# New loads, larger key copies and another order of the first steps in a cross-attention block

## The chip, the cores and the metric

The kernel runs on one core of a Trainium2 chip. The metric is the device time of one execution in microseconds (us), of which the median over several runs is given. A profile of one execution shows where its time goes.

## What is computed

The reference is one transformer block with cross-attention, all in float32:

```python
xq, ctx = layer_norm(x, qn_w, qn_b), layer_norm(context, cn_w, cn_b)
q = (xq @ q_w).reshape(B, N, H, D)
k, v = split((ctx @ kv_w).reshape(B, M, 2, H, D))
attn = einsum('bnhd,bmhd->bhnm', q, k) * D ** -0.5
attn = softmax(where(xa_mask[:, None], -max, attn))
x = x + einsum('bhnm,bmhd->bnhd', attn, v).reshape(B, N, C) @ proj_w + proj_b
h = layer_norm(x, n2_w, n2_b)
return x + gelu(h @ fc1_w + fc1_b) @ fc2_w + fc2_b
```

There are B = 16 batches of N = 256 rows, M = 64 rows of context, C = 128 columns, H = 16 heads of D = 8, and 512 hidden columns.

## The kernel before

Each of the five engines has its own list of instructions, written out by hand, and semaphores tie them together. SP (SyncE) issues nearly all DMAs; it takes them in the order of its list, and a wait holds up all that is behind it. GpSimd (POOL) also issues four small loads.

**Prologue.** Loads of context `cs`, inputs `xs` in three groups (8, 8 and 16 tiles of 128 rows), norm vectors `vec`, the identity `ident`, masks `mkw` and `mktw`, and weights `w` in two parts. ScalarE spreads an identity of 64 rows into `km` (twice) and `rsel` (L466). VectorE takes the statistics of the context (L698), folds the norm's weights into the projections (`wk`, `wq`, `wv`, L717 to L731), and takes the statistics of `xs` tile by tile (`x_stats`), for all 32 tiles. TensorE transposes the context (`context_transposed`), makes the keys of eight batches at a time (`keys`), the values of four batches at a time (`values`, four times, each into the bank `t_bank[n % 2]`, copied by ScalarE in `v_copied`), and transposes and projects the rows of the first batches (`x_transposed`, `project_q`).

**Keys and queries in slots.** A float32 product is made from two parts, high and low. SP copies the parts of keys and queries into groups of partitions within SBUF: `key_slots(n)` makes four copies for the keys of four batches (`ks<-khl`, L272), `slots(b)` five for the queries of batch b (`qm<-qhl` L281 for the maximum, four `qs<-qhl` L284 for the scores), and `copy_mask` copies the mask (`qm<-maskt`, L207). GpSimd spreads the keys over heads: `k_for_max` (`km`, L368) and `k_slots` (`kbd`, L376), and the values: `prepare_v` (`vbd`, L392).

**Steps.** Step i works on three batches at once, in order on TensorE:
- `scores(i, k)` for k = 0 to 3: the products `qs,kbd` and `qm,rsel`, which ScalarE turns into exponentials `pt` (`exps`, L569);
- `max_transposed(i + 1)`: the negative maxima `mc` of the next batch (L962), which ScalarE copies into `qm` (`mct_copied`);
- `scores_for_max(i + 2, k)`: products `km,qm` whose maximum VectorE takes (`maxima`, L751);
- `x_transposed(i + 3)` and `project_q(i + 3)`: the queries of batch i + 3, copied by ScalarE (`q_high`, L506) and VectorE (`q_low`, L743, which subtracts the high part);
- `numerator(i - 1)`, `denominator(i - 1)`, `project(i - 2)`.

The transposes and the queries share one PSUM bank, `misc`, so each must wait until the one before has been read (`qlo_done`, `mct_done`). In the same way `od` serves the biases of the prologue and the numerators. In step 0 VectorE also makes the scales of the 24 late tiles (`variance`, L651 to L657, and `late_start`), and TensorE the product of the bias behind fc1 (`fc1_biases`). GpSimd's `prepare(b)` waits until the scores of step b - 1 are all issued (`t_mm`), and then makes the keys for the maximum of batch b + 1 and the slots of batch b. The steps are followed by the MLP on chunks of four tiles, with TensorE busy nearly throughout.

All matrix products go through the helper at L903, so they are told apart by their tiles.

Of the kernel before, what the change touches and what calls it, by code (L numbers as in the profile page):

```python
# [28 lines left out]
F32 = mybir.dt.float32  # L29
# [5 lines left out]
P = 128  # L35
B, N, M, C = 16, 256, 64, 128
H = 16
# [19 lines left out]

WQ, WK, WV, WP, W1, W2 = 0, C, 2 * C, 3 * C, 4 * C, 4 * C + HID
# [7 lines left out]
def xattn_block(nc, x, ctx_in, mask, mask_t, weights, vecs, rows, ident_in, hsel_in, vsel_in,  # L66
                rsel_in, ident_m_in, out):
    stack = ExitStack()
    with stack:
# [3 lines left out]
        def sem(name):  # L73
# [6 lines left out]
        vec = sb("vec", [P, 6 + KH], F32)  # L80
        row = sb("row", [P, 2, C], F32)
        ident = sb("ident", [P, P], F32)
        hsel = sb("hsel", [P, HG], F32)
        vsel = sb("vsel", [P, 2, R], F32)
        ident_m = sb("ident_m", [P, M], F32)
# [69 lines left out]
        ld_w, ld_f, ld_v, ld_c, ld_k, ld_t, ld_m = (  # L155
            sem("ld_w"), sem("ld_f"), sem("ld_v"), sem("ld_c"), sem("ld_k"), sem("ld_t"), sem("ld_m"))
        ld_x = [sem(f"ld_x{n}") for n in range(3)]
        dve = sem("dve_chain")
        wfold_in, qfold_mm, wready, bfold_mm, b1_done, bv_copied, pb_mm = (
            sem("wfold_in"), sem("qfold_mm"), sem("wready"), sem("bfold_mm"), sem("b1_done"),  # L160
# [5 lines left out]
        ks_loaded = [sem(f"ks_loaded{n}") for n in range(4)]  # L166
# [6 lines left out]
        ld_i, ident_spread = sem("ld_i"), sem("ident_spread")  # L173
# [10 lines left out]
        yo_free = [sem("yo_free0"), sem("yo_free1")]  # L184

# [59 lines left out]
        def _(sp):  # L245
# [3 lines left out]
            sp.dma_start(ident_m[RM:P, :], ident_m_in).then_inc(ld_i, 16)  # L249
            sp.dma_start(cs[:, :, :], ctx_in).then_inc(ld_c, 16)  # L250
            sp.dma_start(xs[:, 0:XC[1], :], x[:, 0:XC[1], :]).then_inc(ld_x[0], 16)
            sp.dma_start(vec[:, :], vecs).then_inc(ld_v, 16)
            sp.dma_start(ident[:, :], ident_in).then_inc(ld_v, 16)
            sp.dma_start(mkw[:, :, :], mask).then_inc(ld_k, 16)
            sp.dma_start(mktw[:, :], mask_t).then_inc(ld_t, 16)
            sp.dma_start(w[:, 0:W1], weights[:, 0:W1]).then_inc(ld_w, 16)
            sp.dma_start(xs[:, XC[1]:XC[2], :], x[:, XC[1]:XC[2], :]).then_inc(ld_x[1], 16)
            sp.dma_start(w[:, W1:WCOLS], weights[:, W1:WCOLS]).then_inc(ld_f, 16)
            sp.dma_start(xs[:, XC[2]:XC[3], :], x[:, XC[2]:XC[3], :]).then_inc(ld_x[2], 16)
# [36 lines left out]
            slots(2, 2)  # L296
            key_slots(1)
            slots(3, 3)

            def next_mask(b, turn):  # L300

                sp.wait_ge(t_mm, value(sp, 4 * b - 12))
# [9 lines left out]
            with sp.Fori(0, B // 4 - 2) as t:  # L312
                for e in range(6, 10):
                    slots(4 * t + e, e % 4)
                    next_mask(4 * t + e + 1, (e + 1) % 4)
            slots(B - 2, 2)
            next_mask(B - 1, 3)
            slots(B - 1, 3)
# [24 lines left out]
        def _(pool):  # L343
            pool.dma_start(row[:, :, :], rows.partition_broadcast(P)).then_inc(ld_m, 16)
            pool.dma_start(hsel[:, :], hsel_in).then_inc(ld_m, 16)
            pool.dma_start(vsel[:, :, :], vsel_in).then_inc(ld_m, 16)
            pool.dma_start(rsel[RX:RM, :, :], rsel_in.bitcast(F32R)).then_inc(ld_m, 16)

# [4 lines left out]
            pool.wait_ge(zero_qm, 4)  # L353
            pool.wait_ge(ld_f, 16)
            pool.wait_ge(ld_v, 32)
            nc.gpsimd.tensor_tensor(w1[:, :], w[:, W1:W1 + HID], vec[:, 4:5].to_broadcast([P, HID]), ALU.mult)\
                .then_inc(w1_done, 1)
            pool.wait_ge(ld_m, 64)
# [47 lines left out]
            pool.wait_ge(w1_hi, 1)  # L406
            nc.gpsimd.tensor_tensor(w1hl[:, 1, :], w1[:, :], w1hl[:, 0, :].bitcast(F32), ALU.subtract)\
                .then_inc(w1_split, 1)
            pool.wait_ge(v_ready, 4)
# [7 lines left out]
            project_bias(1)  # L417

# [8 lines left out]
            pool.wait_ge(ks_loaded[1], 64)  # L427
            two(2)
            two(4)
            pool.wait_ge(ks_loaded[2], 64)  # L430
            pool.wait_ge(ks_loaded[3], 64)
# [16 lines left out]

            residual(0, 0)
# [7 lines left out]
        def _(act):  # L457
# [4 lines left out]
            act.wait_ge(ld_i, 16)  # L462
            for every in (km[0][RM:P, :, :, :].rearrange("p g h m -> p (g h) m"),
                          km[1][RM:P, :, :, :].rearrange("p g h m -> p (g h) m"),
                          rsel[RM:P, :, :].rearrange("p j (e m) -> p (j e) m", m=M)):
                last = nc.scalar.activation(every, ident_m[RM:P, :].unsqueeze(1).to_broadcast([M, H, M]), ACT.Copy)  # L466
# [78 lines left out]
            normalise(2, 0)  # L545

            def v_copied(n):
                act.wait_ge(v_mm, n + 1)
                nc.scalar.activation(vraw[:, 4 * n:4 * n + 4, :],  # L549
                                     t_bank[n % 2][:, :].rearrange("p (b c) -> p b c", c=C),  # L550
                                     ACT.Copy).then_inc(v_ready, 1)

            v_copied(0)
            x_copied(2)
            v_copied(1)
            q_high(2, 2)
            act.wait_ge(w1_done, 1)
            nc.scalar.activation(w1hl[:, 0, :], w1[:, :], ACT.Copy).then_inc(w1_hi, 1)
            v_copied(2)
            mct_copied(0, 0)  # L560
            normalise(3, 1)
            v_copied(3)
# [681 lines left out]
```

## Time and profile before

| | us |
|---|---|
| median of 3 runs | 201.88 |
| lowest and highest | 200.49, 203.6 |
| the profiled execution | 201.99 |
| its span | 200.2 |
| outside the span | 1.79 |
| TensorE busy (share of the span) | 173.1 (86%) |
| VectorE, ScalarE, GpSimd busy | 127.1, 120.7, 101.6 |
| mean granted clock of TensorE | 0.982 of full speed |

A row of the timeline has start, duration, engine, line, operation, tiles and count; what stands in brackets is the idle time ahead of it and what ended that. Several instructions of one kind in a row are one row. PE is TensorE, DVE VectorE, ACT ScalarE, POOL GpSimd, and SPq SP's issue of DMAs. A row such as 3.03 gives a start in us from the start of the span.

### The profile page before, as it was taken

The numbers are of one execution on the slowest core, as the hardware profiler recorded it, in microseconds if no ns is written. First come the engines' busy times: TensorE is split into PE (matmuls) and PEld (weight loads), VectorE is DVE, ScalarE is ACT, GpSimd is POOL, SyncE is SP. The second block draws the span as 40 slices with busy tenths as digits, with TensorE's granted clock in tenths as the row PEclk, the third lists the DMA queues.
The fourth block names the chain that finished last, engine by engine and source line by source line (L and its number), as shares of the span: only waits on it lengthen the run. The fifth ranks groups of instructions, "written<-read, shape, count | busy, mean of one in ns | idle before, by whom it ended". The sixth has DMA issues, their size and how long they took to land.

```text
span 200.2 us, 4514 instructions
## 1 busy us (share of the span) xinstructions
PE 173.1 (86%) x1500; PEld 143.1 (72%) x1500; DVE 127.1 (64%) x350; ACT 120.7 (60%) x245; POOL 101.6 (51%) x86
## 2 busy tenths in 40 slices
PE   0045698979869999999999999889899999999984
PEld 0042478867667788777887778656788998999874
DVE  5589999946535796778867788658497434141111
ACT  6235668767717787777877766734888256336500
POOL 7502299588908777987779777320052022202200
PEclk9999799999969999999999999999999999999999
DMA  4997457565485546444536443000001011001112
GB/s 122 229 412 208 156 182 207 165 183 163 126 237 160 137 132 174 142 134 131 157 133 181 129 137 109 0 0 5 0 0 54 2 52 52 27 25 56 52 44 61
DMA packets 24112, 23.40 MB, mean 117 GB/s; under 512 B 2384, under 2 KB 22992, under 8 KB 23968
## 3 DMA queue, kind: packets, MB, share of 16 engines
q1 hardware_dynamic: 23936, 22.90, 38.5%
q0 software_dynamic: 160, 0.30, 0.9%
q8 instruction: 9, 0.15, 0.3%
q14 instruction: 7, 0.06, 0.1%
HBM read 4.32 MB, written 2.10 MB: 32 GB/s over the span
## 4 chain that ended last, share of the span: by engine, by line
PE 66%; DVE 16%; DMA 6%; SPq 5%; ACT 4%; issue 2%; DVEq 0%; ACTq 0%
PE bank L903 62%; DMA ident<-in_ident 4%; DVE stats L681 3%; DVE mc L751 2%; SPq L272 2%; DMA qm<-qhl 2%; PE bank L1106 2%; PE bank L936 1%; ACT pt L569 1%; SPq L284 1%; DVE allm L668 1%; PE bank L962 1%; DVE cn L711 1%; DVE mean L654 1%; DVE khl L737 1%
## 5 line engine op out<-in xcount | busy, mean ns | idle before, releaser
L751 DVE TENSOR_REDUCE mc<-bank 128x8 f32<-128x512 f32 x64 | 40.8, 680 | 5.2 <-PE bank L903 5.2
L368 POOL TENSOR_TENSOR km<-ks,hsel 32x1024 fp32r<-32x1024 f32 x16 | 30.1, 1883 | 27.5 <-PE bank L903 19.9
L569 ACT ACTIVATE pt<-bank 128x512 f32<-128x512 f32 x64 | 36.6, 598 | 5.5 <-PE bank L903 5.1
L903 PE MATMUL bank<-qs,kbd 128*128 128x256 f32 x128 | 34.7, 299 | 1.8 <-ACT vraw L549 0.6
L625 ACT ACTIVATE pt<-bank,b 128x512 f32<-128x512 f32 x32 | 21.7, 689 | 19.3 <-PE bank L903 19.2
L445 POOL TENSOR_TENSOR cs<-x,row 128x512 f32<-128x512 f32 x8 | 10.3, 1290 | 45.1 <-DVE cn L854 31.7
L903 PE MATMUL bank<-qm,rsel 128*128 128x256 f32 x128 | 32.5, 282 | 0.0
L903 PE MATMUL bank<-km,qm 128*128 128x256 f32 x128 | 28.0, 327 | 3.8 <-DMA qm<-qhl 2.6
L903 PEld LDWEIGHTS bank<-w,pt 128*128 128x128 f32 x256 | 29.7, 192 | 1.6 <-issue 1.0
L376 POOL TENSOR_TENSOR kbd<-ks,hsel 128x1024 fp32r<-128x1024 f32 x16 | 30.1, 1884 | 1.2 <-PE bank L903 1.2
L903 PE MATMUL bank<-w,pt 128*128 128x128 f32 x256 | 29.9, 275 | 0.9 <-DVE cn L854 0.9
L903 PEld LDWEIGHTS bank<-qs,kbd 128*128 128x128 f32 x128 | 24.5, 192 | 3.5 <-ACT pt L569 1.5
L903 PE MATMUL bank<-qs,w1hl 128*128 128x512 f32 x96 | 26.3, 409 | 0.8 <-DVE qs L846 0.8
L903 PEld LDWEIGHTS bank<-qm,rsel 128*128 128x128 f32 x128 | 24.6, 192 | 0.0
L903 PEld LDWEIGHTS bank<-km,qm 128*128 128x128 f32 x128 | 19.6, 196 | 6.2 <-issue 4.9
L903 PEld LDWEIGHTS bank<-qs,w1hl 128*128 128x128 f32 x96 | 16.8, 189 | 4.3 <-DVE qs L846 1.0
L759 DVE TENSOR_TENSOR x<-x,bank 128x256 f32 (+1 forms) x16 | 6.7, 420 | 18.0 <-PE bank L903 18.0
L854 DVE TENSOR_TENSOR cn<-bank,cs 128x512 f32<-128x512 f32 x7 | 4.8, 691 | 20.5 <-PE bank L903 20.5
L903 PE MATMUL bank<-pt,vbd 128*32 128x256 f32 x256 | 17.1, 385 | 0.4 <-DVE on L770 0.4
L903 PE MATMUL bank<-pt,vsel 128*32 128x256 f32 x256 | 16.8, 379 | 0.0
L515 ACT ACTIVATE lnd<-bank 128x256 f32<-128x256 f32 x16 | 6.1, 383 | 16.5 <-PE bank L903 14.5
L491 ACT ACTIVATE xn<-xs,shift,rstd 128x128 f32<-128x128 f32 (+1 forms) x32 | 14.1, 494 | 0.8 <-issue 0.5
(93 smaller groups left out, 269.6 us busy)
## 6 DMA issues: line engine op xcount, KB each, us to landing
qs<-qhl SPq DMA_DIRECT2D x64, 128.0 KB, 2.6
qm<-maskt SPq DMA_DIRECT2D x16, 256.0 KB, 3.3
ks<-khl SPq DMA_DIRECT2D x16, 128.0 KB, 2.8
qm<-qhl SPq DMA_DIRECT2D x16, 128.0 KB, 2.8
out<-cn SPq DMA_DIRECT2D x7, 256.0 KB, 2.3
xs<-in_x SPq DMA_DIRECT2D x2, 512.0 KB, 7.2
xs<-in_x SPq DMA_DIRECT2D x1, 1024.0 KB, 10.9
cs<-in_ctx SPq DMA_DIRECT2D x1, 512.0 KB, 3.7
```

The lines of the kernel that those rows point to most:

```text
L368: nc.gpsimd.tensor_tensor(km[par][0:R, :, :, :], ks[0:R, :, ds(M * b, M)].bitcast(F32).unsqueeze(2).to_broadcast([R, G, HG, M]), hsel[0:R, ...
L376: nc.gpsimd.tensor_tensor(kbd[par][:, :, :, :], ks[:, :, ds(M * b, M)].bitcast(F32).unsqueeze(2).to_broadcast([P, G, HG, M]), hsel[:, :].u ...
L445: nc.gpsimd.tensor_tensor(x1b[par][:, :, :], x1[:, ds(CH * j, CH), :], row[:, 1:2, :].to_broadcast([P, CH, C]), ALU.add).then_inc(x1b_done, 1)
L491: last = nc.scalar.activation(xn[par][:, t, :], xs[:, ds(TB * b + t, 1), :].squeeze(1), ACT.Identity, bias=shift[:, ds(NC + TB * b + t, 1) ...
L515: nc.scalar.activation(lnd[:, :], nd[:, N:2 * N], ACT.Ln).then_inc(ln_done, 1)
L569: nc.scalar.activation(pt[par][:, 2 * k:2 * k + 2, :], t_bank[k % 2][:, :].rearrange("p (j n) -> p j n", j=2), ACT.Exp, scale=SCALE).then_ ...
L625: nc.scalar.activation(gl[par][:, k, :], s_bank[k][:, :], ACT.Gelu, bias=b1[:, k:k + 1])\
L681: last = nc.vector.bn_stats(stats[:, NC + t, :], xs[:, t, :])
L751: nc.vector.tensor_reduce(mc[par][:, t, RX + 8 * half:RX + 8 * half + 8], s_bank[k][:, :].rearrange("p (h m) -> p h m", m=M), AX.X, ALU.ma ...
L759: nc.vector.tensor_tensor(x1[:, ds(TB * b, TB), :], x1[:, ds(TB * b, TB), :], pj[:, 0:N].rearrange("p (t c) -> p t c", t=TB), ALU.subtract ...
L854: nc.vector.tensor_tensor(yo[par][:, :, :], t_bank[par][:, :].rearrange("p (t c) -> p t c", t=CH), x1b[par][:, :, :], ALU.add).then_inc(y_ ...
L903: return nc.tensor.matmul(o, lhsT, rhs, start=start, stop=stop, **kw)
```

## The change

The loads: identity, vectors and the two selectors are one tensor `consts` on the host, loaded second; the weights of the projections come third, the first group of `xs` fourth. Each group of `xs` lies in one piece. The two bias rows are spread on the host and loaded by SP at the end. Only `rsel` is still loaded by GpSimd, behind the first group of `xs`; ScalarE spreads the identity out of `consts`.

The key copies for batches 8 to 15 are four of 512 columns in place of eight of 256 (`key_half`), two behind the queries of batch 4 and two behind those of batch 5. The queries of batch 3 go ahead of the keys of batches 4 to 7. SP's loop over the later batches is written out.

The four products of the fc1 bias move from step 0 into the prologue. Values of batches 0 to 7 stay in the prologue; those of batches 8 to 11 are made at the end of step 0 and those of 12 to 15 in step 1, both in `od`. The queries of batch 3 are transposed ahead of the scores of step 0, and projected between them. On VectorE their low part stands between the second and the third reduction of batch 1. GpSimd makes `w1hl` behind batch 1, and for batch 3 the slots ahead of the keys for the next maximum.

```diff
+            sp.dma_start(consts[:, :], consts_in).then_inc(ld_v, 16)
+            sp.dma_start(w[:, 0:W1], weights[:, 0:W1]).then_inc(ld_w, 16)
+            sp.dma_start(xs[:, 0:XC[1], :], x_group(0)).then_inc(ld_x[0], 16)
...
             for b in range(2, 4):
                 copy_mask(sp, b, b)
-            slots(2, 2)
+                slots(b, b)
             key_slots(1)
-            slots(3, 3)
...
-            next_mask(4, 0)
-            slots(4, 0)
-            key_slots(2)
-            next_mask(5, 1)
-            slots(5, 1)
-            key_slots(3)
-            next_mask(6, 2)
...
+            def key_half(part):
+                sp.wait_ge((k_hi, k_split)[part], 2)
+                for s in (part, part + 2):
+                    sp.dma_start(ks[slot_rows(s), :, 512:1024].bitcast(F32), khl[:, part, 512:1024].bitcast(F32))\
+                      .then_inc(ks_loaded[2], 16)
+            for b in range(4, B):
+                next_mask(b, b % 4)
+                slots(b, b % 4)
+                if b < 6:
+                    key_half(b - 4)
...
-            def prepare(b, par):
+            def prepare(b, par, slots_first=False):
                 pool.wait_ge(t_mm, 4 * (b - 1))
+                if slots_first:
+                    k_slots(b, par)
+                    pool.wait_ge(ks_loaded[1], 64)
+                    k_for_max(b + 1, 1 - par)
+                    return
...
-            act.wait_ge(ld_i, 16)
+            act.wait_ge(ld_v, 16)
...
             normalise(2, 0)
+            normalise(3, 1)
...
+            x_copied(2)
             v_copied(0)
-            x_copied(2)
+            q_high(2, 2)
             v_copied(1)
...
+            v.wait_ge(ld_x[0], 16)
+            x_stats(0, XC[1] // 2)
             inverse_std(0, 0, NC)
...
             for k in range(4):
                 maxima(1, k, 1)
+                if k == 1:
+                    q_low(3, 1)
             variance(stats, N0, NS - N0)
...
             pe.wait_ge(bv_copied, 1)
+            fc1_biases()
             mm(od[:, 0:C], fold[:, 1, :], w[:, WP:WP + C], True, True).then_inc(pb_mm, 1)
...
-            values(0)
             pe.wait_ge(qlo_done, 2)
             x_transposed(2, 0)
+            values(0)
+            project_q(2)
             values(1)
-            project_q(2)
-            values(2)
             for k in range(4):
                 scores_for_max(1, k, 1)
             pe.wait_ge(qlo_done, 3)
             max_transposed(0, 0)
-            values(3)
```

SP, from the queries of batch 4 to those of batch 5. Before (`qm<-qhl` is the first copy of a batch's queries):

```order
L281 DMA qm<-qhl 32x4x256
L284 DMA qs<-qhl 32x4x256 x4
L272 DMA ks<-khl 32x4x256 x4
L207 DMA qm<-maskt 64x4x256
L281 DMA qm<-qhl 32x4x256
L284 DMA qs<-qhl 32x4x256 x4
L272 DMA ks<-khl 32x4x256 x4
L207 DMA qm<-maskt 64x4x256
```

Now, at the same place:

```order
L290 DMA qm<-qhl 32x4x256
L293 DMA qs<-qhl 32x4x256 x4
L318 DMA ks<-khl 32x4x512 x2
L212 DMA qm<-maskt 64x4x256
L290 DMA qm<-qhl 32x4x256
L293 DMA qs<-qhl 32x4x256 x4
L318 DMA ks<-khl 32x4x512 x2
L212 DMA qm<-maskt 64x4x256
```

Two copies of 512 columns stand where four of 256 stood, both times.

TensorE, from the first scores for the maximum to step 0. Before (`wv,ct` are values, `xn` a transpose of rows, `mc` one of maxima, `xt,wq` the queries, `qs,kbd` the scores):

```order
L903 MATMUL bank<-km,qm 128x256 x8
L903 MATMUL bank<-wv,ct 128x128 x4
L936 MATMUL bank<-ident,xn 128x128 x2
L903 MATMUL bank<-wv,ct 128x128 x4
L903 MATMUL bank<-xt,wq 128x256
L903 MATMUL bank<-wv,ct 128x128 x4
L903 MATMUL bank<-km,qm 128x256 x8
L962 MATMUL bank<-ident,mc 128x128 x2
L903 MATMUL bank<-wv,ct 128x128 x4
L903 MATMUL bank<-qs,kbd 128x256
```

Now:

```order
L918 MATMUL bank<-km,qm 128x256 x8
L955 MATMUL bank<-consts,xn 128x128 x2
L918 MATMUL bank<-wv,ct 128x128 x4
L918 MATMUL bank<-xt,wq 128x256
L918 MATMUL bank<-wv,ct 128x128 x4
L918 MATMUL bank<-km,qm 128x256 x8
L981 MATMUL bank<-consts,mc 128x128 x2
L955 MATMUL bank<-consts,xn 128x128 x2
L918 MATMUL bank<-qs,kbd 128x256
```

Two groups of values have left this stretch, and the transposes of batch 3 have come in ahead of the scores.

VectorE, from the reductions of batch 0 to the variance of the late tiles. Before (`pb` and `b` are biases, `qhl` the low part of queries, `mc` the reductions):

```order
L751 TENSOR_REDUCE mc<-bank 128x8 x4
L795 TENSOR_TENSOR pb<-bank,row 128x128
L681 BN_STATS stats<-xs 128x6 x8
L743 TENSOR_TENSOR qhl<-bank,qhl 128x256
L751 TENSOR_REDUCE mc<-bank 128x8 x4
L651 TENSOR_TENSOR sa<-stats 128x24
```

Now:

```order
L769 TENSOR_REDUCE mc<-bank 128x8 x4
L813 TENSOR_TENSOR pb<-bank,row 128x128
L814 TENSOR_TENSOR b<-bank,consts 128x4
L698 BN_STATS stats<-xs 128x6 x8
L761 TENSOR_TENSOR qhl<-bank,qhl 128x256
L769 TENSOR_REDUCE mc<-bank 128x8 x2
L761 TENSOR_TENSOR qhl<-bank,qhl 128x256
L769 TENSOR_REDUCE mc<-bank 128x8 x2
L668 TENSOR_TENSOR sa<-stats 128x24
```

The low part of batch 3's queries stands now between two pairs of reductions.

## Rows read from the trace of the kernel before

**Rows 1.** Timeline of TensorE, steps 0 to 4; start, duration, engine, line, operation

```profile
39.35 0.36 PE L903 MATMUL bank<-qs,kbd 128*128 128x256 f32 x1
...
41.80 0.71 PE L903 MATMUL bank<-km,qm 128*128 128x256 f32 x4 [1.04 <-issue]
...
46.40 0.39 PE L903 MATMUL bank<-qs,kbd 128*128 128x256 f32 x1
...
53.07 0.37 PE L903 MATMUL bank<-qs,kbd 128*128 128x256 f32 x1
...
57.05 1.22 PE L903 MATMUL bank<-km,qm 128*128 128x256 f32 x4 [2.58 <-DMA qm<-qhl]
...
63.43 0.37 PE L903 MATMUL bank<-qs,kbd 128*128 128x256 f32 x1
```

**Rows 2.** Chain of waits in order of time, 49 to 71 us; start, duration, what

```profile
49.38 2.18 SPq L272
...
52.96 3.87 DMA qm<-qhl
...
64.62 0.22 PE bank L962 x2
...
70.91 0.22 PE bank L962 x2
```

**Rows 3.** DMA issues, the page's last part; KB each, median us from issue to landing

```profile
qm<-qhl SPq DMA_DIRECT2D x16, 128.0 KB, 2.8
...
cs<-in_ctx SPq DMA_DIRECT2D x1, 512.0 KB, 3.7
...
ident<-in_ident SPq DMA_DIRECT2D x1, 64.0 KB, 7.5
```

**Rows 4.** Timeline of SP, the key copies of step 2

```profile
48.09 4.12 SPq L272 DMA_DIRECT2D ks<-khl  x4
```

**Rows 5.** A stretch: busy time by engine, granted clock, DMA share, GB/s

```profile
50.50:52.00 1.50, 1.50 (x27) 0.91 (x29) 0.95 (x3) 1.34 (x4) 1.50 (x1) 1.00 0.05 9
```

**Rows 6.** Timeline of all engines, 3 to 16 us

```profile
3.03 2.00 ACT L466 ACTIVATE km<-ident_m 64x1024 fp32r<-64x1024 f32 x2 [0.98 <-DMA ident_m<-in_ident_m]
...
12.57 0.98 PE L903 MATMUL bank<-vec,w 128*128 128x1 f32 x4 [12.57 <-DMA w<-in_weights]
...
12.88 1.64 DVE L681 BATCH_NORM_STATS2 stats<-xs 128x6 f32<-128x128 f32 x8
...
14.55 0.35 DVE L722 SCALAR_TENSOR_TENSOR wq<-w,vec,bank 128x128 f32<-128x128 f32 x1
...
15.25 0.94 DVE L654 TENSOR_SCALAR mean<-mean 128x8 f32<-128x8 f32 x1
```

**Rows 7.** Timeline of TensorE and VectorE, 25 to 40 us

```profile
25.87 1.19 PE L903 MATMUL bank<-km,qm 128*128 128x256 f32 x8
...
31.19 0.42 DVE L743 TENSOR_TENSOR qhl<-bank,qhl 128x256 fp32r<-128x256 f32 x1
...
32.00 0.38 PE L962 MATMUL bank<-ident,mc 128*128 128x128 f32 x2
...
32.22 1.06 PE L903 MATMUL bank<-wv,ct 128*128 128x128 f32 x8
...
38.54 0.95 PE L903 MATMUL bank<-vec,w 128*128 128x1 f32 x8
```

**Rows 8.** Timeline of VectorE and GpSimd, at 35 and at 128 us

```profile
35.10 0.74 POOL L362 TENSOR_TENSOR x<-xs,pb 128x256 f32<-128x256 f32 x1
...
35.17 0.71 DVE L656 SCALAR_TENSOR_TENSOR sq<-sd 128x24 f32<-128x24 f32 x1
...
128.09 0.18 DVE L656 SCALAR_TENSOR_TENSOR sq<-sd 128x24 f32<-128x24 f32 x1
```

**Rows 9.** Timeline of TensorE, the transposed maxima of step 1

```profile
40.38 0.38 PE L962 MATMUL bank<-ident,mc 128*128 128x128 f32 x2
```

**Rows 10.** Costliest groups: busy and mean ns, idle before and releaser

```profile
L751 DVE TENSOR_REDUCE mc<-bank 128x8 f32<-128x512 f32 x64 | 40.8, 680 | 5.2 <-PE bank L903 5.2
```

More of the change, by code:

```diff
@@ L63, in ds, with xattn_block @@
     return bass.ds(start, size)
-def xattn_block(nc, x, ctx_in, mask, mask_t, weights, vecs, rows, ident_in, hsel_in, vsel_in,
-                rsel_in, ident_m_in, out):
+def xattn_block(nc, x, ctx_in, mask, mask_t, weights, consts_in, rows, rsel_in, out):
     stack = ExitStack()
@@ L587, in step @@
                         exps(i, k, par)
-                    if k == 0 and has(i + 1):
+                    if k == (1 if early else 0) and has(i + 1):
                         mct_copied(i + 1, (turn + 1) % 4)
-                    if k == 1 and has(i + 3):
+                    if k == 1 and has(i + 3) and not early:
                         x_copied(i + 3)
-                    if early and k == 0:
+                    if k == (0 if early else 3) and has(i + 3):
+                        q_high(i + 3, (turn + 3) % 4)
+                    if early and k == 2:
                         seeds(2, N0, NS - N0)
-                    if k == (2 if early else 3) and has(i + 3):
-                        q_high(i + 3, (turn + 3) % 4)
+                    if late and k == 2:
+                        v_copied(3)
+                    if early and k == 3:
+                        v_copied(2)
+                        act.wait_ge(w1_done, 1)
+                        nc.scalar.activation(w1hl[:, 0, :], w1[:, :], ACT.Copy).then_inc(w1_hi, 1)
                     if k == 1 and isinstance(i, int) and i == B - 2:
@@ L825, in step @@
                         late_start()
-                    if k == 2 and has(i + 3):
+                    if k == 2 and has(i + 3) and not (isinstance(i, int) and i == 0):
                         q_low(i + 3, 1 - par)
@@ L1058, in step @@
                         scores(i, k, turn)
-                if isinstance(i, int) and i == 1:
+                if early:
+                    project_q(3)
+                    for k in range(2):
+                        scores_for_max(2, k, ahead)
                     pe.wait_ge(qlo_done, 4)
@@ L1063, in step @@
                     max_transposed(i + 1, 1 - par)
-                for k in range(2):
-                    if has(i + 2):
-                        scores_for_max(i + 2, k, ahead)
+                if not early:
+                    for k in range(2):
+                        if has(i + 2):
+                            scores_for_max(i + 2, k, ahead)
                 if has(i):
                     scores(i, 2, turn)
-                if has(i + 3):
+                if has(i + 3) and not early:
                     pe.wait_ge(mct_done, i + 2)
                     x_transposed(i + 3, 1 - par)
+                if isinstance(i, int) and i == 1:
+                    values(3)
                 if has(i + 2):
@@ L1076, in step @@
                     scores(i, 3, turn)
-                if has(i + 3):
+                if has(i + 3) and not early:
                     project_q(i + 3)
@@ L1080, in step @@
                     scores_for_max(i + 2, 3, ahead)
+                if early:
+                    values(2)
                 if has(i - 1):
@@ L1084, in step @@
                     denominator(i - 1, 1 - par, 1)
-                if isinstance(i, int) and i == 0:
-                    fc1_biases()
-                if has(i + 3) and not (isinstance(i, int) and i == 0):
+                if has(i + 3) and not early:
                     pe.wait_ge(qlo_done, i + 4)
@@ L1177, in _, with by_group @@
             chunk_steps(pe, mlp, 1)
+def by_group(tiles):
+    return np.concatenate([tiles[:, XC[n]:XC[n + 1], :].reshape(-1) for n in range(3)])
 def slot_row(p):
```

136 lines of the change are left out of this document (66 added, 70 removed).

## The prediction

> **What bounds the kernel now.** I read the timeline of TensorE first, because in the attention steps it is the engine that the others wait for. Step i begins with the first `qs,kbd` product of batch i: 39.35 for step 1, then 46.40, 53.07 and 63.43 [rows 1]. The steps last 7.05, 6.67 and 10.36 us. The chain of waits gives the undisturbed length: the transposes of the maxima come at 64.62 and 70.91, 6.29 apart [rows 2]. So step 3 costs 4.07 us too much and step 1 about 0.75. In step 3 TensorE stood 2.58 us for the queries of batch 5, and then ran the same four products in 1.22 us that took 0.71 in step 1 [rows 1]: its clock had fallen to half, and about 1.4 us of the 4.07 is that.
>
> Why the queries were late stands in the chain: their copy was issued at 52.96 and landed 3.87 later [rows 2], where the usual copy takes 2.8 [rows 3]. It was issued late because SP still worked off four key copies, 4.12 us together [rows 4]; one of them took 2.18 us to issue [rows 2], so the others about 0.6 each, while the DMA engines were 5% busy [rows 5]. SP's issue time was short there, not bandwidth.
>
> Ahead of the steps the prologue bounds. TensorE has nothing until 12.57 [rows 6], because the weights are the eighth load of SP's queue, and VectorE waits for `ident`, 7.5 us from issue to landing, where the context, issued early, took 3.7 [rows 3]. From there VectorE carries the chain almost without a gap to the folded weights at 14.55 [rows 6], and on to the first maximum scores at 25.87 [rows 7].
>
> **The sum, part by part**, as times at five marks. The profiled execution took 201.99 us, 0.05% above the median of 201.88: its span of 200.2 and 1.8 around it. The sum is made against 201.99.
>
> *Loads, mark 1: the folded weights.* Context, constants and weights now go first, without small loads or GpSimd-issued loads between. The context is issued one load earlier (0.65), so lands near 4.6, and the 105 KB of constants I put at 5.1, an estimate from the 512 KB in 3.7. The old `ident` landed at 10.6, and the weights were folded 3.9 later. New: ScalarE's three spreads of the identity, 1.0 each (at 3.03 in the old trace [rows 6]), now wait for the constants, so they end at 8.05 instead of 5.97; the seeds add 0.5. Behind them come the old 3.9 less 0.4 (the two fold operations are done meanwhile) less 0.8 (half of the eight statistics, 1.64 [rows 6], are done meanwhile). That is 8.55 + 2.7 = 11.3 against 14.55. Gain 3.2; I take 3.1. Bounds: if the constants land as slowly as `ident`, 1.5 + 7.5 = 9.0, the gain is 0; if as fast as possible, 3.7.
>
> *Mark 2: first maximum scores.* A VectorE operation of this prologue was stretched: `mean` at 15.25 took 0.94 us [rows 6]. The same happened at 35.17, 0.71 us, and it ended as GpSimd's addition at 35.10 ended; alone at 128.09 it takes 0.18 [rows 8]. GpSimd's weight scaling now comes earlier, so the first variance gets back 0.65, and the second, where GpSimd has nothing to do any more (`w1hl` is moved behind it), 1.05 of its 2.1. "SBUF — State Buffer" of the Trainium skill, section Who interferes with whom, states that VectorE with two SBUF inputs and GpSimd lock each other out for a whole instruction. By that rule 1.7 us come back; if these operations were slow for a reason of their own, none would, and the time would be 1.7 us later. The rows side with the rule.
> Against it stand the four fc1 bias products, put between the keys and the queries of batch 1. They took 0.95 us as eight passes in step 0 [rows 7], but four such passes took 0.98 in the early prologue [rows 6]. TensorE is little used there now, so I take the slow rate, 1.95; the bound is 0.95. So 3.1 + 0.65 − 1.95 = 1.8 earlier: 24.1 instead of 25.87. Bounds −1.3 (slow loads) and 3.4.
>
> *Mark 3: transposed maxima of batch 0, 32.00 before* [rows 7]. The transposes of batch 2 stand now ahead of `values(0)`, and need `xn`, which ScalarE had 2.3 us behind mark 2. Behind that: transposes 0.4, values 1.06, queries 0.6, values 1.06, scores 1.2; together 6.7 instead of 6.1, though `values(2)` and `values(3)` (1.06 each [rows 7]) are no longer here. So 30.8, 1.2 earlier.
>
> *Mark 4: transposed maxima of batch 2, 40.38 before* [rows 9]. This is the step that speaks against the change. VectorE reduces two score banks of batch 1, and then waits for the queries of batch 3 before the other two. These come only after: transposes and the ScalarE copy of batch 0's maxima (0.85), transposes of batch 3 (0.35), two groups of scores (1.0, from 39.35 to 40.38 [rows 1, 9]), the projection (0.5), the copy (0.4), the subtraction (0.42 [rows 7]). That is 3.5 from 30.8, to 34.3; two reductions of 0.68 [rows 10] end at 35.6. Before they ended at 34.0. From 1.2 early VectorE is 1.6 late, and TensorE stands about 1.7 us in step 0. Then 1.05 comes back from the variance, 0.35 from the subtraction no longer in step 0, and 0.35 is lost since the seeds' operation waits for a later exponential. Mark 4 is at 40.9: 0.5 late.
>
> *Mark 5: step 2.* In step 1 TensorE stood 1.04 us for the queries of batch 3 [rows 1]. They are now copied seven us ahead, so this goes; but `values(3)`, 1.06, takes the place. GpSimd's new order (slots, then keys for the maximum) needs 3.76 us behind the last scores, and the old one 1.9; by my count it ends 0.2 ahead of the need. Step 2 starts at 46.9, 0.5 late.
>
> *Step 3.* SP between the queries of batches 4 and 5: eight key copies become four of twice the size, two on each side of batch 5. The queue there was five query copies at 0.6 and a gap each (3.1), keys 4.12 [rows 4], a mask copy (0.7): 7.9 us in a step of 6.3. New: 3.1 + 1.3 + 0.7 = 5.1. The copy for batch 5 then leaves when its queries are made, 1.9 us earlier than its old issue counted from the step, and lands before TensorE comes to it. The wait of 2.58 and the half clock behind it go: 4.07, of which I leave 0.15 for a copy longer than 2.8. What is late next is nothing but TensorE itself.
>
> Sum: −0.5 + 3.9 = 3.4 us. 201.99 − 3.4 = **198.6 us**. The later steps, the MLP and the tail are unchanged, and so is the work of TensorE.
>
> **Rivals.**
> *A, the prologue's gain is kept.* If the bias products run at the fast rate and `xn` of batch 2 is not late, 1.0 to 2 us more arrive at step 2, since VectorE and TensorE both shift. For it: the rates differ by a factor of two [rows 6, 7], and I chose the slow one. Against: the wait for batch 3's queries remains. 201.99 − 3.4 − 1.6 = 197.0.
> *B, the stall of step 3 stays in part.* If one of the two big copies takes as long to issue as the one at 49.38, 1.6 longer, the queue is 6.7 us, more than a step, and the copies of twice the size may hold up batch 5's landing by another 1. TensorE then waits 1 to 2 us and the clock may fall: 1.5 to 2.8 of the 4.07 stay. 200.6. For it: the long issue came right here. Against: the queue has 1.2 us to spare.
> *C, slower.* TensorE's clock. Before, it fell in the one wait of 2.58 us of the steps and not in that of 1.04. The new waits in step 0 (1.7) and before mark 4 (1.6) lie between. If it falls in both, each costs 1.4, and the half clock in step 0 makes the next scores late for VectorE, which carries mark 4 (one reduction, 0.7). 198.6 + 3.5 = 202.1: slower than before from the point at which both waits bring a fall.
> *D, SP's loop is now written out*, 54 copies in line. If every tenth issue took 2.18 us there, and fell on a query copy, four steps would lose 1.2 each: 203.4. Against: in the old trace the long ones came where SP had no pause, and SP pauses in each step. "Runtime: NRT & Kernel Launch" of the Trainium skill, section Instruction fetch mechanics, states that straight code is fetched ahead and that a taken branch is what stalls; by that D costs nothing, and no row here ties a wait to a fetch.
>
> **How the numbers follow.** Forecast 0.50; A 0.26 at 197.0; B 0.18 at 200.6; C 0.04; D 0.02. The predicted time is the forecast's. The range takes A with some more of the loads' bound (−1.4) and B whole: 195.6 to 201.0. Faster by over 2%, which is about what a measurement of this kernel can tell from no change, means under 197.84: nearly all of A and a third of the forecast, 0.42. Slower by over 2% means above 206: 0.02. The rest, 0.56, is within 2%.
>
> **What would show it.** Right: TensorE's first product near 6 us; folded weights near 11.3; first maximum scores near 24; a gap of 1.5 to 2 us in VectorE between two pairs of reductions of batch 1, and one in TensorE in step 0; step 2 starting near 46.9; step 3 lasting about 6.4 us at full clock. Wrong: step 2 before 45.5 (then A, and mark 4 is the step that failed), step 3 over 7.5 us (B), PEclk below 9 between 30 and 60 us (C), long issues of SP followed by waits of TensorE beyond 60 us (D), or steps of another length than 6.3 beyond 60 us.

## The result, and the profile after

| | before | after |
|---|---|---|
| median us | 201.19 | 210.37 |
| lowest and highest | 200.26, 203.6 | 208.37, 210.99 |
| ratio, 95% interval | | 1.0455 [1.0346, 1.0565] |
| span of the profiled execution | 200.2 | 209.2 |
| its mean granted clock | 0.982 | 0.959 |

Ratios and their intervals go only by executions within 1.5% of the fastest of their kernel; medians are over all.

The forecast was 198.6 us in a range of 195.6 to 201.0; the kernel became 9.2 us slower. The rows of after, in the order of the marks. First the timeline of all engines in the prologue (they answer to [rows 6, 7]):

```profile
8.73 0.87 DVE L698 BATCH_NORM_STATS2 stats<-xs 128x6 f32<-128x128 f32 x4 [0.26 <-DMA xs<-in_x]
...
12.23 0.35 DVE L740 SCALAR_TENSOR_TENSOR wq<-w,consts,bank 128x128 f32<-128x128 f32 x1
...
12.62 1.03 POOL L360 TENSOR_TENSOR w<-w,consts 128x512 f32<-128x512 f32 x1 [2.63 <-DMA w<-in_weights]
12.65 1.04 DVE L669 TENSOR_TENSOR mean<-stats 128x8 f32<-128x8 f32 x1
...
21.19 1.71 PE L918 MATMUL bank<-consts,w 128*128 128x1 f32 x8
...
25.09 2.15 PE L918 MATMUL bank<-km,qm 128*128 128x256 f32 x8
...
31.37 0.38 PE L981 MATMUL bank<-consts,mc 128*128 128x128 f32 x2
```

Marks 1, 2 and 3 were forecast at 11.3, 24.1 and 30.8; they stand at 12.23, 25.09 and 31.37. All are earlier than before, each by 0.6 to 1 us less than I worked out. At mark 1 that is the first group of inputs: four of the eight statistics, which I had put ahead of the seeds, wait for it and begin at 8.73 only. An operation on `mean` is stretched again, to 1.04 us (before it was the one of L654, now it is the one of L669), beside GpSimd's scaling of the weights: both engines' work had moved forward together, so the 0.65 that I booked did not come.

Then the timeline of TensorE (answering to [rows 1, 9]; the first `qs,kbd` of a batch begins a step):

```profile
38.72 0.36 PE L918 MATMUL bank<-qs,kbd 128*128 128x256 f32 x1
...
46.55 0.69 PE L981 MATMUL bank<-consts,mc 128*128 128x128 f32 x2 [6.65 <-DVE mc L769]
...
54.21 0.39 PE L918 MATMUL bank<-qs,kbd 128*128 128x256 f32 x1
...
60.94 0.37 PE L918 MATMUL bank<-qs,kbd 128*128 128x256 f32 x1
...
64.83 1.22 PE L918 MATMUL bank<-km,qm 128*128 128x256 f32 x4 [2.47 <-DMA qm<-qhl]
...
71.29 0.36 PE L918 MATMUL bank<-qs,kbd 128*128 128x256 f32 x1
...
86.34 0.73 PE L918 MATMUL bank<-km,qm 128*128 128x256 f32 x4 [0.90 <-DMA qm<-qhl]
```

Here is nearly the whole difference. Step 1 lasts 15.49 us (7.05 before), with a wait of 6.65 for VectorE's maxima, and step 2 begins at 54.21 where I forecast 46.9: 7.3 us. Step 3 lasts 10.35, not 6.4: the wait for batch 5's queries, which was to go, is there with 2.47 us: 3.95. A further wait of 0.90 is new. Together 12.2, and the profiled execution (210.99) lies 12.4 above the forecast.

What VectorE did in step 1, beside GpSimd (timeline of both):

```profile
37.92 1.91 POOL L371 TENSOR_TENSOR km<-ks,consts 32x1024 fp32r<-32x1024 f32 x1 [5.54 <-PE bank L918]
38.17 1.76 DVE L680 SCALAR_TENSOR_TENSOR sa<-var,rseed 128x24 f32<-128x24 f32 x1 [0.53 <-ACT rseed L488]
39.80 1.90 POOL L379 TENSOR_TENSOR kbd<-ks,consts 128x1024 fp32r<-128x1024 f32 x1
39.96 2.46 DVE L681 TENSOR_TENSOR sq<-sa,rseed 128x24 f32<-128x24 f32 x1
41.66 0.62 POOL L400 TENSOR_TENSOR vbd<-vraw,consts 128x256 f32<-128x256 f32 x1
42.26 0.74 POOL L365 TENSOR_TENSOR x<-xs,pb 128x256 f32<-128x256 f32 x1
42.46 0.59 DVE L682 SCALAR_TENSOR_TENSOR rstd<-sq,rseed 128x24 f32<-128x24 f32 x1
42.97 1.25 POOL L424 TENSOR_TENSOR w1hl<-w,w1hl 128x512 fp32r<-128x512 f32 x1
43.08 1.18 DVE L691 TENSOR_TENSOR rstd<-rstd,allm 128x24 f32<-128x24 f32 x1
44.30 0.18 DVE L692 TENSOR_TENSOR shift<-mean,rstd 128x24 f32<-128x24 f32 x1
```

Six dependent operations of VectorE on 24 columns (`late_start`, the scales of the late tiles) stand between batch 2's first reduction and the other three. Four of them took 0.59 to 2.46 us, and each ends 0.04 to 0.14 us behind the end of a GpSimd operation: 39.93 behind 39.83, 42.42 behind 42.28, 43.05 behind 43.00, 44.26 behind 44.22. The fifth and the sixth, with GpSimd idle, take 0.18. GpSimd's own five operations (1.91, 1.90, 0.62, 0.74, 1.25) are as long as in the kernel a1 below, where VectorE's chain is over before they start (1.90, 1.91, 0.62, 0.72, 1.27). The chain took 6.5 us where it took 1.27 before.

The rest of mark 5 is TensorE's clock. Busy time of the engines by stretch, then granted clock, DMA share and GB/s:

```profile
42.00:44.00 2.00, 0.00 (x0) 0.00 (x0) 1.93 (x3) 0.00 (x0) 2.00 (x3) 1.00 1.05 211
44.00:46.00 2.00, 0.00 (x0) 0.00 (x0) 1.93 (x6) 1.26 (x3) 0.22 (x1) 0.51 0.05 11
...
50.00:52.00 2.00, 2.00 (x15) 1.97 (x13) 0.68 (x1) 1.09 (x3) 0.16 (x1) 0.78 0.00 0
```

TensorE did nothing from about 40 us on, the clock stood at half (1.2 GHz) from 44 us, and it came back after 50. From the transposed maxima to step 2 are 7.66 us, where before they were 6.02, a wait of 1.04 included.

### The profile page after: what moved, and what is told of

It is laid out like the page before. It is cut to its first block, busy times and chain, and to the rows that moved or that the text cites. A ratio compares the mean times of both kernels' runs of the same rounds, so it can differ in the third digit from the quotient of the medians.

```text
span 209.2 us, 4480 instructions
## 1 busy us (share of the span) xinstructions
PE 177.4 (85%) x1500; PEld 146.7 (70%) x1500; DVE 133.3 (64%) x350; ACT 120.8 (58%) x245; POOL 100.0 (48%) x83
## 4 chain that ended last, share of the span: by engine, by line
PE 70%; DVE 12%; DMA 8%; ACT 7%; issue 2%; SPq 1%; ACTq 0%; DVEq 0%
PE bank L918 64%; DMA qm<-qhl 5%; DMA xs<-in_x 3%; PE bank L955 2%; ACT pt L580 2%; PE bank L981 2%; PE bank L1133 2%; DVE mc L769 1%; DVE sq L681 1%; DVE sa L680 1%; DVE cn L730 1%; DVE stats L698 1%; ACT xn L505 1%; ACT qhl L520 1%; DVE rstd L691 1%
## 5 line engine op out<-in xcount | busy, mean ns | idle before, releaser
L371 POOL TENSOR_TENSOR km<-ks,consts 32x1024 fp32r<-32x1024 f32 x16 | 30.4, 1904 | 32.2 <-PE bank L918 24.5
L379 POOL TENSOR_TENSOR kbd<-ks,consts 128x1024 fp32r<-128x1024 f32 x16 | 30.5, 1906 | 8.9 <-PE bank L918 8.9
L918 PE MATMUL bank<-km,qm 128*128 128x256 f32 x128 | 29.3, 340 | 3.6 <-DMA qm<-qhl 3.4
L918 PEld LDWEIGHTS bank<-km,qm 128*128 128x128 f32 x128 | 21.1, 210 | 5.9 <-issue 4.7
L918 PE MATMUL bank<-pt,consts 128*32 128x256 f32 x256 | 16.8, 379 | 0.0
## 6 DMA issues: line engine op xcount, KB each, us to landing
xs<-in_x SPq DMA_DIRECT2D x1, 1024.0 KB, 12.4
```

The source lines that it names most:

```text
L371: nc.gpsimd.tensor_tensor(km[par][0:R, :, :, :], ks[0:R, :, ds(M * b, M)].bitcast(F32).unsqueeze(2).to_broadcast([R, G, HG, M]), hsel[0:R, ...
L379: nc.gpsimd.tensor_tensor(kbd[par][:, :, :, :], ks[:, :, ds(M * b, M)].bitcast(F32).unsqueeze(2).to_broadcast([P, G, HG, M]), hsel[:, :].u ...
L918: return nc.tensor.matmul(o, lhsT, rhs, start=start, stop=stop, **kw)
```

## The experiments

### The scale operations beside GpSimd

My theory after the result: `late_start` lost its time to GpSimd. The changed kernel's GpSimd begins batch 2's operands 0.2 us before the seeds are ready; the kernel before had those scales done, at 36.65 to 37.92, ahead of GpSimd's start at 38.11. Two kernels, one to take the overlap out of after, one to put it into before.

```diff
+            pool.wait_ge(scales_ready, 2)
             prepare(2, 0)
```

> The changed kernel, but GpSimd waits until VectorE has made the scales of the late tiles before it makes the keys of batches 3 and 2. Theory 1 (in step 0 VectorE's six small scale operations each wait behind GpSimd's 1.9 us operations): they take 1.3 to 1.5 us in place of 6.5, TensorE waits 1 to 2 us ahead of the maxima of batch 2 in place of 6.65 and keeps its full clock, and the time falls by 6 to 7 us, to 203.5 against 210.4. Rival (the scale operations are late for another reason, the seeds or the memory traffic): they still take over 4 us and the time stays within 1 us of 210.4.

Measured: 202.0 us, ratio 1.0059 [1.0014, 1.0104], 8.4 less than after. VectorE and GpSimd, and behind them TensorE, in the timeline of this kernel:

```profile
37.68 0.18 DVE L682 TENSOR_TENSOR sq<-sa,rseed 128x24 f32<-128x24 f32 x1
...
38.55 0.18 DVE L694 TENSOR_TENSOR shift<-allm,shift 128x24 f32<-128x24 f32 x1
...
38.81 1.90 POOL L371 TENSOR_TENSOR km<-ks,consts 32x1024 fp32r<-32x1024 f32 x1 [7.02 <-PE bank L919]
...
40.58 0.44 PE L982 MATMUL bank<-consts,mc 128*128 128x128 f32 x2 [1.38 <-DVE mc L770]
...
49.08 0.74 PE L919 MATMUL bank<-km,qm 128*128 128x256 f32 x4 [1.39 <-POOL km L371]
...
56.83 0.74 PE L919 MATMUL bank<-km,qm 128*128 128x256 f32 x4 [1.25 <-DMA qm<-qhl]
```

All six are back at 0.18 us, mark 4 stands at 40.58, and the clock is 1.0 over the whole span. The start differs by 0.7 us between the two profiles, so compare mark 3 to mark 4: 9.94 us here (30.64 to 40.58), 15.18 in after, 10.1 by the forecast. Traffic of the DMA engines does not explain the difference: SP's key copies (L281) run beside the chain in a1 as in after, with 160 GB/s from 37.4 to 38.8. GpSimd begins batch 2's operands 7.1 us behind the first scores, in after 5.5: that is what the wait costs it.

The mirror image, in the kernel before:

```diff
             def late_start():
+                v.wait_ge(t_mm, 4)
                 inverse_std(2, N0, NS - N0)
```

> The kernel before, but VectorE holds the scales of the late tiles back until the scores of step 0 are issued, when GpSimd starts its keys. Theory 1: the six operations stretch from 1.3 to 4 us or more, most of them ending where a GpSimd operation ends, and the kernel before becomes 3 to 6 us slower. Rival: they take 1.3 us, only later, and the time grows by the hold alone, about 1.5 us, or less.

Measured: 208.32 us, ratio 1.0357 [1.0285, 1.043]. Its timeline:

```profile
38.94 1.89 POOL L368 TENSOR_TENSOR km<-ks,hsel 32x1024 fp32r<-32x1024 f32 x1 [2.05 <-PE bank L904]
39.11 1.81 DVE L664 TENSOR_TENSOR sq<-sa,rseed 128x24 f32<-128x24 f32 x1
...
40.96 1.77 DVE L665 SCALAR_TENSOR_TENSOR rstd<-sq,rseed 128x24 f32<-128x24 f32 x1
...
46.58 0.66 PE L963 MATMUL bank<-ident,mc 128*128 128x128 f32 x2 [5.21 <-DVE mc L751]
```

The scales held up by 1.17 us, with nothing else changed, cost 7.1, more than the 3 to 6 that I expected. The overlap is shown from both sides.

### SP's issue, or what the DMA engines carry

The prediction's largest term, 3.9 us, was that batch 5's queries are late because SP is long in issuing key copies. Two kernels from before: one with the changed key copies alone, one with the changed loads alone.

```diff
             slots(4, 0)
-            key_slots(2)
...
+                if b < 6:
+                    key_half(b - 4)
```

> The kernel before with four key copies of 512 columns in place of eight of 256 for batches 8 to 15, and SP's loop written out; nothing else. Theory S (step 3 stalls since SP issues too long, as predicted): the wait of 2.6 us for batch 5's queries and the half clock behind it go, time 3 to 4 us below before. Theory D (the DMA engines are full, and the copies of twice the size land as late or later): batch 5's copy is issued earlier but lands after 4 to 6 us in place of 3.9, the wait stays over 1.5 us, time within 1.5 us of before.

Measured: 202.62 us, ratio 1.0069 [1.0028, 1.0111] (the profiled execution took 204.06). The wait of 2.4 us stays; batch 5's copy was issued at 53.18 and took 5.50 to land.

> The kernel before with the new loads (one tensor of constants, weights third, inputs in one piece per group, bias rows by SP) and the statistics split in two; all orders of the steps as before. If the changed kernel's start carries over: folded weights at 12.2 (14.55 before), first maximum scores at 23.5 (25.87), and 2.3 us less in all, 199. Rival (the gain is used up by a later wait, the stall of step 3 above all, whose copies come just as late): steps start earlier but the end is within 1 us of before.

Measured: 200.68 us, ratio 0.9963 [0.9909, 1.0016]. The first maximum scores stand at 22.41 and step 0 at 29.36, against 25.87 and 33.04 of before, yet the waits grew: "issue" 2.7 us in two waits, queries 3.1 in two. Of 3.5 us at the start 0.5 are left in the median, and the interval holds no change at all.

The DMA issues of after, on its page (answering to [rows 3]; KB each, median us to landing), and its chain of waits show the same as b2:

```profile
qm<-qhl SPq DMA_DIRECT2D x16, 128.0 KB, 3.0
...
ks<-khl SPq DMA_DIRECT2D x4, 256.0 KB, 5.3
```

```profile
58.57 0.39 ACT qhl L520
58.96 0.02 issue
58.98 5.62 DMA qm<-qhl
```

The copy leaves SP the moment ScalarE has made its source, as I forecast, and then needs 5.62 us. In the kernel before the source was ready at 51.07, by ScalarE's timeline:

```profile
50.69 0.38 ACT L506 ACTIVATE qhl<-bank 128x256 fp32r<-128x256 f32 x1
```

The copy was issued at 52.96 and landed at 56.83 [rows 2]: 5.8 us from ready to landed, 1.9 of them ahead of the issue. The shorter issue only moved the time from in front of the issue to behind it. b3 shows the same from the other side: its four key copies took 2.54 us to issue, not 4.12, and TensorE still waited 2.18 us for batch 5's queries.

### Versions of the changed kernel

Each of these starts from a1. One spreads the four key copies, one goes back to the old order of GpSimd for batch 3, one does both, one takes the queries of batch 3 back into step 0.

```diff
-                if b < 6:
-                    key_half(b - 4)
+                if b < 8:
+                    key_copy(b - 4)
```

> The changed kernel with GpSimd's wait for the scales (as in a1_gpsimd_waits, 202.0 us, ratio 1.006) and the four key copies of batches 8 to 15 one behind the queries of each of batches 4 to 7, where they stood in pairs behind batches 4 and 5. Theory D (batch 5's queries land late because the DMA engines work through the bytes queued in front of them): one key copy less lies ahead of batch 5's copy, so it lands at most 3.3 us after its issue (a1: 4.39), TensorE's wait of 1.25 us for it is under 0.3, and the time is 1 to 2 us under a1's, 200 to 201 us. Rival (the landing is slow for another reason): the landing stays over 4 us and the wait over 1 us, time 202.

```diff
-            prepare(3, 1, True)
+            pool.wait_ge(ks_loaded[1], 64)
+            prepare(3, 1)
```

> As a1_gpsimd_waits, with GpSimd's operands of batch 3 in the order of the kernel before: key times scale for the maximum first, the block-diagonal slots behind. Theory: a1's wait of 1.39 us at 49.08 for the keys of batch 3's first scores is the new order's (slots first); it goes, and the time is about 1.3 us under a1's, 200.7 us. Rival: the wait moves to the slots or to the queries of batch 5, whose landing takes as long as ever, and the time is that of a1, 202.

> The two edits a2_spread_key_copies and a3_keys_for_max_first together. If both waits (1.39 and 1.25 us) go and nothing takes their place: 2.6 us under a1's 202.0, 199.4 us, ratio to the kernel before 0.993, steps 1 to 3 at 6.3 to 6.8 us each. Rival (each wait only uncovers the next, the DMA engines set when batch 5's queries are there): 200.7 to 202 us, ratio 1.0.

> As a1_gpsimd_waits, with the projection and the queries of batch 3 taken back into step 0, the order of the kernel before, on all engines. Theory (my prediction's mark 4): the early queries cost VectorE a gap of 2.09 us between two pairs of batch 1's maxima and TensorE 1.44 us in step 0; without them the maxima of batch 2 come up to 1.5 us earlier after batch 0's, and a wait of about 1 us for batch 3's queries returns in step 1: time within 1 us of a1's 202.0, on the faster side. Rival (early queries pay): over 1 us slower than a1, 203 or more.

| kernel | expected us | median us | ratio, interval | waits of TensorE in steps 1 to 5 |
|---|---|---|---|---|
| a1 | 203.5 | 202.0 | 1.0059 [1.0014, 1.0104] | GpSimd 1.39; queries 1.25, 0.25 |
| a2 | 200 to 201 | 199.99 | 0.9926 [0.9884, 0.9968] | GpSimd 1.40; queries 0.50 |
| a3 | 200.7 | 202.6 | 1.010 [1.007, 1.013] | queries 2.50 |
| a4 | 199.4 | 201.13 | 0.9985 [0.995, 1.002] | queries 1.22, 0.83 |
| a5 | 202 | 204.13 | none (4 runs) | "issue" 0.98; queries 0.21, 2.46, 0.30 |

Left out is TensorE's wait for VectorE ahead of mark 4, 1.38 to 1.40 us in a1 to a4 and 1.11 in a5.

a3's theory fell. Its wait for GpSimd went, all 1.39 us, and the wait for queries grew from 1.25 to 2.50: the second had been partly paid in the first. Between a2 and a4, too, the queries' waits grow, by 1.55 as the 1.40 goes. So these waits are not to be added up; they look like one resource behind them with a fixed amount of work, which the next kernels are to test. a5 tells little by its time, over 202.12 to 205.69 in four runs; in its profile step 2's products for the maximum come 17.31 us behind the first scores, and in a1 17.38, and only then does it lose, at batch 5's queries. By these two profiles the early queries of batch 3 neither pay nor cost up to there.

### Where the key copies stand

If the key copies are that work, their place is free. In the kernel before they go two batches later, and GpSimd waits for them only ahead of batch 8. The copies have b2's size, and the edit is shown against b2:

```diff
-                if b < 6:
-                    key_half(b - 4)
+                if b in (6, 7):
+                    key_half(b - 6)
```

> The kernel before with one change: the key copies of batches 8 to 15 (in the size of 512 columns, as in b2_key_copies_only) go behind the queries of batches 6 and 7 instead of 4 and 5, and GpSimd waits for them only ahead of batch 8. Theory D (step 3 waits because of the bytes that stand in front of batch 5's queries in the DMA engines, 512 KB of keys among them in b2): batch 5's copy lands 3.3 us or less after its issue, the wait of 2.4 to 2.6 us and the half clock behind it go, step 3 lasts 6.3 to 6.8 us instead of 10.4, and the time is 3 to 4 us under the kernel before: 197.5 us, ratio 0.98. Rival (the landing is slow whatever stands ahead, the stretch of 11.8 us from batch 4's first query copy to batch 5's landing is fixed): wait of 2 us or more stays, 201 us. Second rival: the stall moves to the batches behind whose queries the keys now stand, 201 us as well.

Measured: 202.75 us, ratio 1.0072 [1.0032, 1.0112]. The theory's gain did not come, its second rival did. Steps 2 to 4 last 6.52, 6.30 and 6.29 us, and the stall stands whole in step 5, in chain and timeline:

```profile
63.76 0.39 ACT qhl L509
64.14 0.02 issue
64.16 5.84 DMA qm<-qhl
```

```profile
70.23 1.22 PE L906 MATMUL bank<-km,qm 128*128 128x256 f32 x4 [2.69 <-DMA qm<-qhl]
```

Again a copy issued at once, 5.84 us under way, behind the first pair of key copies. The same edit in a3 (a6: 202.05 us, ratio 1.0033 [0.9978, 1.0087], wait 2.85 at 69.23), with `w1hl` later as well (a7: 202.92, 1.0063 [1.0027, 1.01], wait 2.84), and in b3 (b6: 203.04, 1.0066 [1.0026, 1.0107], wait 3.31) gave the same. The times expected were 198.5 to 199.5 for a6 and 196 to 197 for b6; a7 was to take as long as a6 or up to 1.3 us less, and took no less.

> As a3_keys_for_max_first (202.6 us, wait of 2.50 us for batch 5's queries), with the key copies of batches 8 to 15 behind the queries of batches 6 and 7. Theory D: the wait of 2.50 and the half clock behind it go, 3 to 4 us less than a3, 198.5 to 199.5 us. Rival: the wait stays above 1 us or moves two steps on, 201 to 202.6 us.

> As a6_keys_first_late_key_copies, with GpSimd's 1.27 us for the low part of the second MLP weights moved behind the operands of batch 3. GpSimd's operands of batch 3 are then 1.27 us earlier. If they bound nothing in a6 (a4_both showed no wait for them), the time is a6's within 0.3 us; if they do, up to 1.3 us less.

> The kernel before with the new loads (b3_loads_only, 200.68 us, ratio 0.996) and the late key copies of b4 together. b3's steps began 2.4 us earlier, and part of it was used up in step 1's waits and in the stall of step 3. If the late key copies take that stall away, its early start is kept as well: 196 to 197 us, ratio 0.975. Rival: the two edits give no more than b4 alone.

What is common is the amount. Between the queries of two batches SP orders 640 KB of queries, 256 KB of mask and the keys. With 512 KB of keys it is 1408 KB in a step of 6.3 us, 229 GB/s; that is so in before, after and all versions so far but two, in four pieces or in two, and TensorE waits 2.1 to 3.3 us in each (in a1 1.25, behind its wait of 1.39). With 256 KB (a2, a4) it is 1152 KB, 187 GB/s, and the waits are 0.5 to 1.2.

The amount also shows in the time from the issue of one batch's first query copy to the landing of the next batch's. SP's timeline of before, after and a4, for batch 4, and a4's chain for batch 5:

```profile
44.90 0.56 SPq L281 DMA_DIRECT2D qm<-qhl  x1
```

```profile
52.69 0.56 SPq L290 DMA_DIRECT2D qm<-qhl  x1
```

```profile
46.46 0.56 SPq L290 DMA_DIRECT2D qm<-qhl  x1
```

```profile
52.61 4.37 DMA qm<-qhl
```

With 512 KB of keys between them it is 11.93 us in before (44.90 to 56.83), 11.91 in after (52.69 to 64.60), and 11.3 to 12.7 in the ten other kernels of that amount, wherever the keys stand. With 256 KB it is 10.52 in a4 (46.46 to 56.98). So 256 KB less are worth some 1.4 us, and it makes no difference whether 512 KB are issued in four pieces or in two.

One copy of 128 KB a step makes 1024 KB, 166 GB/s (again against b2; GpSimd waits for the copies ahead of batches 8 and 12):

```diff
-                if b < 6:
-                    key_half(b - 4)
+                if b < 12:
+                    key_copy(b // 4 + 1, b % 4)
```

> The kernel before with the key copies of batches 8 to 15 in their old size (128 KB each, 256 columns), but one behind the queries of each of batches 4 to 11, where they stood four behind batch 4 and four behind batch 5. In b4_before_late_key_copies the stall of step 3 went and came back whole in step 5 (2.69 us for the queries of batch 7), behind the first pair of key copies: so what stands ahead of one batch's queries makes the wait, and its place is free. If one copy of 128 KB a step fits beside the queries and the mask (at 170 GB/s a step of 6.3 us has room for 1070 KB, and needs 640 + 256 + 128 = 1024), no wait over 0.5 us is left in steps 3 to 10, step 3 lasts 6.3 to 6.8 us, and the time is 3 to 4 us under before: 197.5, ratio 0.982. Rival (the query copies themselves already fill the queue, each added copy costs a wait of its own somewhere): small waits in several steps, 200 to 202, ratio 1.0.

> As b7_one_small_copy_a_step, with the new loads of b3_loads_only (ratio 0.996, its steps began 2.4 us earlier). Theory: with no stall behind it, the earlier start is kept in part, 1 to 2 us less than b7: 196 us, ratio 0.975. Rival: as in b6 (203.0 beside b4's 202.8) the loads give nothing, and the time is b7's.

> The changed kernel with GpSimd's wait for the scales, its operands of batch 3 in the old order (both as in a3_keys_for_max_first, 202.6 us), and one 128 KB key copy behind the queries of each of batches 4 to 11. Theory: the waits for queries (2.50 in a3, 1.22 in a4) go, and the time is 2 to 3 us under a4_both's 201.1 at best, 198.5 to 199.5, ratio 0.988. Rival: a wait of over 1 us stays in step 2 or 3, 201 us.

| kernel | expected us | median us | ratio, interval |
|---|---|---|---|
| b7, before with the small copies | 197.5 | 199.26 | 0.9899 [0.9862, 0.9937] |
| b8, with the new loads too | 196 | 198.05 | 0.9775 [0.9714, 0.9836] |
| a8, a3 with the small copies | 198.5 to 199.5 | 198.87 | 0.9853 [0.9801, 0.9906] |

Waits of TensorE in b7 from 60 us to the end of the steps, in all, times, longest:

```profile
PE bank L908 <- DVE x L764: 0.5, 1, 0.5
PE bank L908 <- DVE on L775: 0.4, 1, 0.4
PE bank L908 <- ACT pt L574: 0.3, 1, 0.3
```

And its transposed maxima:

```profile
41.10 0.38 PE L967 MATMUL bank<-ident,mc 128*128 128x128 f32 x2
...
55.01 0.38 PE L967 MATMUL bank<-ident,mc 128*128 128x128 f32 x2
61.58 0.38 PE L967 MATMUL bank<-ident,mc 128*128 128x128 f32 x2
67.87 0.38 PE L967 MATMUL bank<-ident,mc 128*128 128x128 f32 x2
```

Before, the timeline has the last of these at 70.74:

```profile
70.74 0.38 PE L962 MATMUL bank<-ident,mc 128*128 128x128 f32 x2
```

No wait for a DMA is left. From 41.10 to 67.87 are 26.77 us; before, from 40.38 [rows 9] to 70.74, they were 30.36. That is 3.59 us gained in the steps. b7's profile is 0.72 us late at the first of these rows already, and the profiled executions differ by 2.75 us (201.99 and 199.24), the medians by 2.2, not by the 3 to 4 that I expected. b8 and a8 have no wait for queries either, and b8 has the lowest median of the study. Its ratio, 1.6 to 2.9% below before, rests on three of its six executions. Its interval overlaps with a8's: that the change's new order around step 0 gives or costs anything on top of the loads and the spread copies is not shown.

## Why the prediction was wrong

*Marks 1 to 3* were right in direction and 0.6 to 1 us too early. At mark 1 the constants landed at 4.85 (5.1 by the sum) and the seeds ended at 8.56 (8.55), but the four statistics that were to be done meanwhile waited for their inputs and came behind. The bias products took 1.71 us (I took the slow rate, 1.95). The 0.65 for the first variance failed: I let GpSimd's weight scaling come earlier and forgot that the variance comes earlier too. The first maximum scores took 2.15 us instead of 1.19.

*Mark 4, the step that failed first.* The gap in VectorE was forecast at 1.5 to 2 us (2.09), TensorE's in step 0 at 1.7 (1.44), and the second variance was to give back 1.05 (it gave 1.16: 1.01 us, from 36.02 to 37.03, for 2.17 before). Then I put the six scale operations behind it at their old price, 1.27 us, and they took 6.53. I weighed the mutual stretching of VectorE and GpSimd for the variance, where it was to give time back, and did not ask what else of VectorE's now comes beside GpSimd. "SBUF — State Buffer" of the Trainium skill, section Who interferes with whom, states that VectorE with two SBUF inputs and GpSimd lock each other out for a whole instruction. By that rule the trace agrees on VectorE's side: 0.18 us became up to 2.46 for operations of that kind. That GpSimd is held up in turn, none of the rows shows. (The row at 15.25 that I also put under the rule has one input only, so the rule as I quoted it does not reach it; why it took 0.94 us stays open.) The delay of the seeds that brought the two engines together was in my own sum (0.35 for "a later exponential", and VectorE 1.6 late). Price: mark 4 is 5.65 us late, 0.57 of them from mark 3 and 5.1 from this step, and the half clock adds 1.6, as a1 and b1 show.

*Mark 5.* Right as an increment: in a1, where mark 4 stands at 40.58, step 2 begins at 46.26, 5.7 later; I had 6.0. GpSimd's new order for batch 3, which by my count was 0.2 ahead of the need, cost a wait of 1.39, in a1 and a2.

*Step 3.* This term of the sum, 3.9 us, gave nothing: the wait and the half clock stayed. The stall itself is worth 3.59 us, by b7, so its size was read rightly, but it goes with the amount of data ordered between two batches' queries, not with SP's issue. I read the 5% of busy DMA engines beside a long issue [rows 5] as proof that bandwidth was plenty; that was a hole of 1.5 us, and the same stretch in after and in b4 has no such hole and no shorter wait. My sum of the queue counted issue times and no bytes. Rival B named the copies of twice the size, yet only as 1 us of landing.

*Rivals.* None had the scale operations. C had a fall of the clock in the waits of step 0 and 1 as its condition; in after the wait of 1.44 in step 0 left the clock at 1.0, as did the three of 1.38 to 1.46 in a1, and it was the 6.65 that brought it down. D did not happen: SP's written-out loop stands in b7 too, which has no wait for it.

What stays open: why data ordered at 229 GB/s do not go through when single stretches move more (257 GB/s from 64 to 66 us of after), and whether the long issues of SP are a consequence of the full queue. That it is the bytes rather than the number of copies follows by elimination: fewer copies of the same bytes (b2) changed nothing, but no kernel changed the bytes alone.

## What to carry to other kernels

When a change delays short dependent VectorE operations, look in the trace at what GpSimd does at their new place, and price each of them by GpSimd's operation beside it, not by its own length. For a wait on a DMA, count the bytes ordered between two deadlines as well as the issues: if their rate is near what the queue moves, spread the transfers that are not urgent one at a time over the steps, for moved in one piece they take the stall along. Waits in a row before one resource are not a sum: removing one lengthened the next by nearly as much.

## What was not expected of the hardware

- Four VectorE operations of 0.18 us took 1.76, 2.46, 0.59 and 1.18 us beside GpSimd, whose operations (1.90, 1.90, 0.62, 0.74, 1.25 us) took no longer. One of the four waited through two GpSimd operations. VectorE lost whole instructions, GpSimd nothing that can be seen.
- A copy of 128 KB within SBUF took 2.8 us to land as a median [rows 3]. With 512 KB of keys and 256 KB of mask ordered ahead of it, it took 5.50 to 6.46 us in b2, after, b4, a6 and b6, where it was issued as soon as its source was ready, 4.39 in a1, where TensorE's wait of 1.39 had made its source later, and 3.87 and 5.11 in before and b3, where the four key copies held its issue up.
- A wait of 2.1 to 2.9 us of TensorE did not always bring the clock down. Its granted clock fell to about half behind 2.58 us in before, 2.47 in after and 2.85 in a6, and stayed at 1.0 behind 2.18 in b3, 2.46 in a5 and 2.84 in a7. So the 1.4 us that the half clock cost in before's step 3 do not belong to every such wait.
